# Attention scores and row maxima: four heads on 32-row tiles from two rounded 32-bit parts per number

## The chip, the cores and the metric

The kernel runs on the 8 NeuronCores of one Trainium2 chip (two dies of four cores). Every core works on two of the sixteen batch items (`B = 2`) and does not talk to the others. The metric is the device time of the slowest core, in microseconds.

## What is computed

One decoder layer in float32: causal self-attention over 256 tokens, cross-attention from the 256 tokens to 1601 context rows, and a mixture of 8 experts of which each token takes 2. There are 16 heads of size 8.

```python
B, S, SE, D, H, FF, E, K = (2, 256, 256, 128, 16, 512, 8, 2)   # the context has 1601 rows
def _attn(q_in, k_in, v_in, wq, bq, wk, bk, wv, bv, wo, bo, causal):
    Q = (q_in @ wq + bq).reshape(Bq, Sq, H, HD)
    Kp = (k_in @ wk + bk).reshape(Bq, Sk, H, HD)
    V = (v_in @ wv + bv).reshape(Bq, Sk, H, HD)
    scores = jnp.einsum('bqhd,bkhd->bhqk', Q, Kp) / jnp.sqrt(jnp.float32(HD))
    if causal:
        scores = jnp.where(mask, scores, -jnp.inf)
    a = jax.nn.softmax(scores, axis=-1)
    return jnp.einsum('bhqk,bkhd->bqhd', a, V).reshape(Bq, Sq, Dm) @ wo + bo
x = _layernorm(x + _attn(x, x, x, ..., True), ln1_g, ln1_b)
x = _layernorm(x + _attn(x, encoder_output, encoder_output, ..., False), ln2_g, ln2_b)
x = _layernorm(x + _moe(x, ...), ln3_g, ln3_b)
```

## The kernel before, in words

Every core runs five instruction streams (PE = TensorE, DVE = VectorE, ACT = ScalarE, POOL = GpSimd, SP = the queue that issues DMAs). One string, `ORDER`, is a list of some 900 small operations written out by a planner; each letter takes the next operation of one of the streams of `streams()`. Every engine goes through the same list, `PLAN`, and issues its own part of each operation, so the list is the order of each engine's queue, and semaphores tie the engines together.

**Heads and parts.** A head has only 8 numbers per token, and a product of bf16 numbers alone would be too coarse. So each number of Q and K is cut into three bf16 parts (`PARTS = 3`), and the six products of parts that matter (`TERMS = 6`, `Q_PARTS`, `K_PARTS`) are laid below one another as contraction rows: `HD * TERMS` = 48 rows and 3 rows (`MROWS`) for the maximum, 51 rows, on a tile of 64 partitions (`HROW = 64`). Two heads share the 128 partitions: `kx[b]`, `qx[b]`, `ks[b]` have 8 such pairs. `cut_q`, `cut_qk` (DVE), `k` (ACT, DVE, POOL) make the parts; `spread_rows` (lines 779 to 788) puts parts of queries and of self-attention keys onto their rows by small matmuls against a 0/1 matrix `sel`; the context's keys go to DRAM and back by DMA (`store_k`, `load_k`).

**Maxima.** The softmax subtracts the true row maximum. In cross-attention `half_maxima` computes, per head and 128 queries, the scores against 512 keys as one matmul into one PSUM bank of a ring of three (`LATE_RING`), and DVE reduces the bank to one column of `m_raw_c`. A group of 4 heads has 24 such banks and 2 banks with the last 65 keys of two heads each (26 in all, 208 over the kernel). `shift` (DVE, then POOL with 5 small operations) cuts the maximum into 3 bf16 parts in `m_part`; `shift_rows` transposes them (PE) and ACT copies them into the 3 maximum rows of `qx`, so that a later matmul gives score minus maximum.

**Scores, exponentials, sums.** A unit is one tile of 128 keys for 4 heads: `half_scores` is four matmuls of 256 columns into a slot of two banks (two slots), ACT takes the exponential of 1024 columns at once into `pt`, and `sums` multiplies it by the values: a float32 matmul per head on a quarter of the array's columns, four side by side, into `o_ps`. `teams` and `APART` cut the first and the last group of cross-attention into two teams of one pair of heads: the exponentials of the first team can start when half of the group's maxima are there.

**Self-attention** works the same way with a mask that is added by a matmul of full height (`identb`, `maskq`, `maskk`) ahead of the products, in `scores` and `maxima`.

**After attention** each batch item goes through `chain` (transpose, projection, layer norm), the routing, and the experts (`hidden`, `expert_out`): matmuls of rounded 32-bit operands (`F32R`), three per product, 256 columns each.

**Names in the profile.** One helper records almost everything, at line 285, so rows are told apart by tiles: `ps<-kx,qx` with 64x512 is a maximum's matmul, `ps<-qx,kx` with 64x256 a score's, `ps<-pt,vc` a sum's, `ps<-bf_consts` a mask's, `m_raw_c<-ps` DVE's maximum, `pt<-ps` ACT's exponential, `ps<-qk_part,sel` the spreading, `ps<-x_hi,w_lo` and the like the experts. A float32 matmul leaves two records, an `F32R` one leaves one.

Of the kernel before, what the change touches and what calls it, by code (L numbers as in the profile page):

```python
# [21 lines left out]
F32 = mybir.dt.float32  # L22
BF16 = mybir.dt.bfloat16
# [8 lines left out]
HD = D // H  # L32
P = 128
QT = S // P
NPAIR = H // 2
# [11 lines left out]
MCOLS = HROW + MROWS + 1  # L47
# [4 lines left out]
HALVES = ("scores0", "scores1")  # L52
HALVES_IN_TURN = ("scores1", "scores0")
# [6 lines left out]
KPAD = SE + SE % 2  # L60
FC = FF // P
BF16_ONES = float(np.frombuffer(np.uint32([0x3F803F80]).tobytes(), np.float32)[0])
# [25 lines left out]
APART = (("c", 0, 0), ("c", B - 1, HG - 1))  # L88


def teams(side, b):

    out = []
    for g in range(HG):
        out += [(g, 0, 1), (g, 1, 1)] if (side, b, g) in APART else [(g, 0, HPG // 2)]
    return out


TEAMS = {(side, b): teams(side, b) for side in "sc" for b in range(B)}


def units(side, b):

    out = []
    for n, (_, _, pairs) in enumerate(TEAMS[side, b]):
        tiles, step = (QT if side == "s" else KT), (2 if pairs == 1 else 1)
        out += [(n, tuple(range(k, min(k + step, tiles)))) for k in range(0, tiles, step)]
    return out


UNITS = {key: units(*key) for key in TEAMS}


def last_unit(side, b, n):

    return max(u for u, (team, _) in enumerate(UNITS[side, b]) if team == n)


def ends_team(op):
    name, side, b, u = op  # L120
    return last_unit(side, b, UNITS[side, b][u][0]) == u


def half_maxima_of(b, g, team):

    return KT + 1 if ("c", b, g) in APART and team[1] == 0 else 2 * KT
# [20 lines left out]
def maxima(groups):  # L147

    for side, b, i in groups:
        g, first, _ = TEAMS[side, b][i]  # L150
        if side == "c":
            begin = half_maxima_of(b, g, TEAMS[side, b][i - 1]) if first else 0
            yield from (("half_max", side, b, 2 * KT * g + n)
                        for n in range(begin, half_maxima_of(b, g, TEAMS[side, b][i])))
        else:
            yield from (("max", side, b, 3 * (g // 2) + k) for k in ((1 + g % 2,) if g % 2 else (0, 1)))
        yield ("shift", side, b, i)
# [7 lines left out]
def rows_of_shift(side, b, g):  # L165

    twice = side == "s" or (b, g) == (B - 1, len(TEAMS[side, b]) - 1)
    return ("shift_rows2" if twice else "shift_rows", side, b, g)


def streams():


    groups = [(side, b, g) for side in "sc" for b in range(B) for g in range(len(TEAMS[side, b]))]
    tiles = [(side, b, u) for side in "sc" for b in range(B) for u in range(len(UNITS[side, b]))]
# [5 lines left out]
        s=[("scores", *tile) for tile in tiles if tile[0] == "s"]  # L181
        + [(name, *tile) for tile in tiles if tile[0] == "c" for name in HALVES_IN_TURN],
        m=list(maxima(groups)),
        t=[rows_of_shift(*group) for group in groups],
        x=[("exp", *tile) for tile in tiles],
        y=[("o_copy", *group) for group in groups],
        u=[("sums", *tile) for tile in tiles],
# [3 lines left out]
        d=[("st_k", "c", 0, n) for n in range(NSL)] + [("ld_k", "c", 0, g) for g in range(HG)],  # L191
        e=[("st_k", "c", 1, n) for n in range(NSL)] + [("ld_k", "c", 1, g) for g in range(HG)],
        q=[("resid", "s", b, 0) for b in range(B)],
# [13 lines left out]
aaavmibikmmkrrmmrrmmmkktvdtmtssmmssuuxxxxtssmuuymxmymqxssmxxduumymuuyt000t00t00ssmxs00xvmks0yxuummmqvmmxmsxmmu  # L207
duytxxmmummssmmmksmummmuyxtmmmsssmmxyumssxxsmzz0mssmmmmuumxmdu11dmtexxmssssmmumkssmmuummxkdumssssmmyzzmxxumsss
smmummssxxmummx1mmssssm1xxummtummxxssmmussyxmmxxsxsuxmmssummussmssmummuup1mmssvssmssmme11uxuummxxssmmu1mssmmss
xmxutmssmuxxmssmmuummssssdyx1vvxxmmsseummuvmsssmmsuxx1msuxxmssxsmmxumummssssmmum1xssmumssmtumsmsuummmsxxsxuuym  # L210
sssexxxxxmmxsumssxmumsxmsumssmumssssmmdxuumxmssmussmmummssssxmmuutssmmuummwxxswsmuysxxsmmsxxsexuxmmssumssmmexe
eusmssswwmmumssmuumssmmxxuuxmmssssmmummss22xtuwwwm2ssmssmmuumssmmsusmmssummumssxwwxssxmmuummssmssmyuxxuxxxxxxm
ssmmuumxxmssssmmummmssu2twssm2uussxm2xmmwwsszummxssssuyuuss2mmmssxusxxxsmmxu2mmswssms2uumxxxss22tuussxxmssm2mu
xxxmwssussmmussuysmmmmsssuussus2suxx2xxsstussusswwcxxxussssyuxuss22uxssussc2222uuuxxx2y33h333h3hz3hhj33zz333hh
h3jhjh333hh33jj3hh3hjhhhj3hhjhhhhjjhjhhhjhhjhjjhooojooozzzzzzoooo
# [12 lines left out]
USES = dict(half_max=1, rows_q=2, rows_k=2, keys4=4, queries4=3, qk=2, v=1, k=1, val=1, max=2, shift_rows=1, shift_rows2=2, o_tok=1, o_t=1, proj=1, x_t=1, q=1, logit=1,  # L228
            comb_t=1, expert_out=1, sum_t=1)
def place(plan):  # L230


    at, used, ring, turn = {}, [0] * BANKS, EARLY_RING, 0
    for op in plan:
        if op[0] == "scores" and ring is EARLY_RING:
# [17 lines left out]
SLOT = numbered("scores", HALVES_IN_TURN[0], "hidden")  # L253
SUMS = numbered("sums")
GROUP = numbered("o_copy")
SPLIT = {op: n for n, op in enumerate(op for op in PLAN if op[0] in ("qk", "k", "q"))}
# [37 lines left out]
def decoder_layer(nc, a, out):  # L294
    with ExitStack() as ctx:  # L295
# [18 lines left out]
        bf16_consts = sb("bf16_consts", [P, 4, P], BF16)  # L314
        identb = bf16_consts[:, 0, :]
        maskq = bf16_consts[:, 1:2, :]
        maskk = bf16_consts[:, 2:4, :]
        sel = sb("sel", [P, 2, 2, PARTS, P], BF16)
        half = sb("half", [P, 1])
        zeros = sb("zeros", [P, BANK], BF16)  # L320
        negone = sb("negone", [P, 1])
# [7 lines left out]

        kx1 = sb("kx1", [P, NPAIR, KPAD], BF16)  # L330
        qx1 = sb("qx1", [P, NPAIR, S], BF16)
# [4 lines left out]
        m_raw = [sb(f"m_raw_c{p}", [P, 32]) for p in range(2)]  # L336
        m_late = sb("m_late", [P, 2, 2, HPG])
        mx = [sb(f"mx{p}", [P, QT, HPG]) for p in range(2)]
        m_top = sb("m_top", [P, QT, HPG], BF16)
        m_rest = [sb(f"m_rest{p}", [P, QT, HPG]) for p in range(2)]  # L340
        m_part = [sb(f"m_part{p}", [P, QT, HPG // 2, MCOLS], BF16) for p in range(2)]
        osb = sb("osb", [P, max(len(team) for team in TEAMS.values()), S])
# [31 lines left out]
        def pair_of(name, shape, dt=F32):  # L374
            return [(f"{name}{n}", shape, dt) for n in range(2)]

        early = layer(*pair_of("ks", [P, NPAIR, S], BF16), *pair_of("qk_part", [P, PARTS, 2 * S], BF16),
                      *pair_of("x_in", [P, QT, D]), *pair_of("xT", [P, S]), *pair_of("cq_part", [P, PARTS, S], BF16),
# [101 lines left out]
        def wait_shift(eng, side, b, g):  # L480

            rows = rows_of_shift(side, b, g)
            for j in range(USES[rows[0]]):
                wait_out(eng, rows, j)
# [1081 lines left out]
```

## Time and profile before

| | us |
|---|---|
| median of 3 runs | 269.81 (269.22 to 294.35) |
| the profiled execution | 272.5 |
| its span on the slowest core (5) | 270.9 |
| spans of the other seven cores | 266.7 to 267.3 |
| PE busy / DVE / ACT / POOL of the span | 252.9 / 221.4 / 201.3 / 116.9 |

The span runs from the first to the last instruction of the core; the profiled execution's own time is 1.6 us more than it. The slowest core has one stretch at half the TensorE clock near the start, and its span is some 4 us over the others'. A busy PE is not PE at its peak: the ends of matmuls are modelled, so the starts of successive matmuls tell more than the busy time.

### The profile page before, as it was taken

Reading aid. Unit: us, or ns where it says so; the run is one execution under the profiler, and the core shown is the slowest. Engines: PE = TensorE matmul, PEld = TensorE weight load, DVE = VectorE, ACT = ScalarE, POOL = GpSimd, SP = SyncE. Lnnn points to the kernel's source line nnn. Section 1 sums busy time; section 2 is a strip of 40 time slices with the busy share of each in tenths; the row PEclk is TensorE's granted clock in tenths of the full one; section 3 lists DMA queues with packets and bytes.
Section 4 is the critical chain, followed back from the end, with each engine's and each line's share of the span. In section 5 each row is a group of like instructions: output and inputs, shape, how many; then the busy total and the mean of one; then the engine's idle time right before and its main releaser. Section 6 shows DMA issues by size and latency. Waiting matters only on the chain.

```text
span 270.9 us, 7067 instructions; the slowest of 8 cores (266.7 to 270.9 us)
## 1 busy us (share of the span) xinstructions
PE 252.9 (93%) x2747; PEld 146.5 (54%) x2747; DVE 221.4 (82%) x466; ACT 201.3 (74%) x312; POOL 116.9 (43%) x199
## 2 busy tenths in 40 slices
PE   6579998999999999999999999999999899999994
PEld 2455655543443434454334363344432799999993
DVE  2839856679899999988899988989877396897885
ACT  3427764576668697988999878889999677996840
POOL 8008614363306531301001878659885067321342
PEclk9979999999999999999999999999999999999999
DMA  6932341015411587500000222303110310004001
GB/s 131 319 119 58 94 93 36 2 40 111 111 41 44 113 165 160 124 0 2 4 0 2 78 80 80 97 22 100 59 40 4 117 43 0 2 0 157 2 0 42
DMA packets 12769, 18.24 MB, mean 67 GB/s; under 512 B 2992, under 2 KB 6976, under 8 KB 12736
## 3 DMA queue, kind: packets, MB, share of 16 engines
q1 hardware_dynamic: 12592, 17.63, 24.7%
q8 instruction: 22, 0.36, 0.6%
q10 hardware_dynamic: 144, 0.16, 0.3%
q14 instruction: 11, 0.09, 0.2%
HBM read 15.05 MB, written 2.74 MB: 66 GB/s over the span
## 4 chain that ended last, share of the span: by engine, by line
PE 70%; DVE 16%; ACT 5%; DMA 4%; issue 2%; SPq 1%; POOL 0%; POOLq 0%; DVEq 0%
PE ps L285 70%; DVE m_raw_c L285 12%; DMA xT<-in_xt 4%; ACT pt L285 3%; DVE mx L285 1%; SPq L595 1%; DVE h_lo L285 1%; DVE fin L285 0%; DVE o_tok_s L285 0%; ACT qx L285 0%; ACT x1t L285 0%; DVE bst_e L285 0%; DVE rsum_s L285 0%; DVE rest_k L285 0%; POOLq L295 0%
## 5 line engine op out<-in xcount | busy, mean ns | idle before, releaser
L285 DVE TENSOR_REDUCE m_raw_c<-ps 128x1 f32<-128x512 f32 (+1 forms) x208 | 124.3, 663 | 10.4 <-PE ps L285 9.7
L285 ACT ACTIVATE pt<-ps 128x1024 f32<-128x1024 f32 (+2 forms) x122 | 115.2, 982 | 17.2 <-PE ps L285 15.8
L285 PE MATMUL ps<-pt,vc 128*9 128x256 f32 (+1 forms) x832 | 61.1, 381 | 0.3 <-ACT pt L285 0.2
L285 PE MATMUL ps<-kx,qx 64*128 64x512 bf16 (+1 forms) x256 | 59.2, 335 | 2.1 <-DVE m_raw_c L285 0.8
L285 PE MATMUL ps<-qx,kx 64*128 64x256 bf16 (+1 forms) x416 | 47.7, 272 | 0.5 <-ACT pt L285 0.3
L285 PEld LDWEIGHTS ps<-kx,qx 64*128 64x128 bf16 x256 | 18.5, 93 | 35.7 <-DVE m_raw_c L285 14.7
L285 POOL TENSOR_TENSOR m_top<-mx,one 128x8 bf16<-128x8 f32 (+1 forms) x18 | 3.6, 201 | 68.3 <-DVE mx L285 68.2
L285 PEld LDWEIGHTS ps<-qx,kx 64*128 64x128 bf16 (+1 forms) x416 | 20.4, 95 | 18.0 <-ACT pt L285 8.8
L285 ACT ACTIVATE ht<-ps,wc 128x256 f32<-128x256 f32 x64 | 25.8, 472 | 2.7 <-PE ps L285 2.1
L285 PEld LDWEIGHTS ps<-pt,vc 128*9 128x9 f32 (+1 forms) x832 | 15.0, 89 | 22.9 <-issue 13.7
L285 DVE TENSOR_TENSOR h_lo<-ht,h_hi 128x512 fp32r<-128x512 f32 x32 | 23.6, 756 | 3.0 <-ACT h_hi L285 2.6
L285 POOL TENSOR_TENSOR w_lo<-stage,w_hi 128x512 fp32r<-128x512 f32 x16 | 20.4, 1274 | 1.3
L285 POOL TENSOR_TENSOR acc<-acc,scaled 128x256 f32<-128x256 f32 x12 | 10.7, 890 | 21.3 <-DVE scaled L285 21.1
L285 POOL TENSOR_TENSOR w_hi<-stage,one 128x512 fp32r<-128x512 f32 x16 | 16.6, 1038 | 6.2 <-PE ps L285 3.9
L285 PE MATMUL ps<-x_hi,w_lo 128*128 128x256 f32 x64 | 18.5, 289 | 0.0
L285 PE MATMUL ps<-h_hi,w_lo 128*128 128x256 f32 x64 | 18.3, 285 | 0.0
L285 ACT COPY qx<-ps 3x512 bf16<-3x512 bf16 (+1 forms) x27 | 13.9, 516 | 5.7 <-PE ps L285 5.5
L285 PE MATMUL ps<-h_lo,w_hi 128*128 128x256 f32 x64 | 18.1, 283 | 0.0
L285 PE MATMUL ps<-x_lo,w_hi 128*128 128x256 f32 x64 | 18.1, 283 | 0.0
L285 PE MATMUL ps<-x_hi,w_hi 128*128 128x256 f32 x64 | 18.1, 283 | 0.0
L285 PE MATMUL ps<-h_hi,w_hi 128*128 128x256 f32 x64 | 18.1, 283 | 0.0
L285 ACT CAST h_hi<-ht 128x512 fp32r<-128x512 f32 x21 | 13.0, 621 | 6.3 <-PE ps L285 5.3
(163 smaller groups left out, 410.2 us busy)
## 6 DMA issues: line engine op xcount, KB each, us to landing
stage<-in_w SPq DMA_DIRECT2D x16, 256.0 KB, 2.8
kx<-ck_scr SPq DMA_DIRECT2D x16, 150.1 KB
ck_scr<-k_part SPq DMA_DIRECT2D x18, 128.0 KB, 2.4
comb_rows<-comb_scr SPq DMA_DIRECT2D x8, 256.0 KB, 3.8
kx<-ck_scr SPq DMA_DIRECT2D x16, 100.1 KB
ctx_t<-in_ctx SPq DMA_DIRECT2D x6, 256.0 KB, 9.1
kx<-ck_scr SPq DMA_DIRECT2D x16, 50.0 KB
rows<-in_rows SPq DMA_DIRECT2D x1, 512.0 KB, 8.7
```

The source lines that it names most:

```text
L285: instruction = op(*args, **kwargs)
L595: sp.dma_start(ctx_t[b][:, k0:k0 + kn], a["ctx"][b, :, k0:k0 + kn]).then_inc(ctx_in_sem[b][n], 16)
```

## The change

Each number of Q and K is now cut into two rounded 32-bit parts (`F32R`), with three products of parts: 24 rows and 2 maximum rows, 26 in all, on a tile of 32 partitions. Four heads share the 128 partitions, so `kx`, `qx`, `ks` have one block per group of four heads.

```diff
-TERMS = 6
-Q_PARTS = (0, 0, 0, 1, 1, 2)
-K_PARTS = (0, 1, 2, 0, 1, 0)
-RUNS = ((0, 3), (3, 2), (5, 1))
-PARTS = 3
-PT = 3
-MROWS = PARTS
+PARTS = 2
+Q_PARTS = (0, 1, 0)
+K_PARTS = (0, 0, 1)
+TERMS = len(Q_PARTS)
+MROWS = 2
+RUNS = ((0, 2, 0), (2, 1, 1))
-HROW = 64
+HROW = 32
+PT = 4
-APART = (("c", 0, 0), ("c", B - 1, HG - 1))
+def tiles_of_step(d):
+    return tuple(range(2 * d, min(2 * d + 2, KT)))
+def max_of(n):
+    block, at = divmod(n, HPG)
+    return (at + HPG // 2) % HPG, block
+SPREAD = 2
+FILLS = [(b, g) for b in range(B) for g in range(HG) if b or g >= SPREAD]
...
-        kx1 = sb("kx1", [P, NPAIR, KPAD], BF16)
-        qx1 = sb("qx1", [P, NPAIR, S], BF16)
+        kx1 = sb("kx1", [P, HG, KPAD], F32R)
+        qx1 = sb("qx1", [P, HG, S], F32R)
...
+            def scores_of_tile(op):
+                name, side, b, u = op
+                k, n = int(name[-1]), SLOT[op[1:]]
+                d, first = u // 2, HPG // 2 * (u % 2)
+                g = d // STEPS
+                kt = tiles_of_step(d % STEPS)[k]
+                if k == 0:
+                    if kt == 0 and first == 0:
+                        wait_shift(pe, "c", b, g)
+                    at_least(pe, exped, n - 1)
+                r = keys_in(kt)
+                for hd in range(2):
+                    own = head_rows(first + hd)
+                    last = mm(slot_banks(n)[0:r, hd, k * S:(k + 1) * S], kx[b][own, g, kt * P:kt * P + r],
+                              qx[b][own, g, :], start=True, stop=True)
+                if kt == tiles_of_step(d % STEPS)[-1]:
+                    last.then_inc(scored, 1)
+            def masks(op):
...
+                for hd in range(2):
+                    mm(slot_banks(n)[:, hd, 0:3 * P], identb, maskk, start=True, stop=False)
+            def scores(op):
...
+                for hd in range(2):
+                    own = head_rows(first + hd)
+                    mm(slot_banks(n)[:, hd, 0:P], ks[b][own, g, P:S], qx[b][own, g, P:S], start=False, stop=False)
+                for hd in range(2):
+                    own = head_rows(first + hd)
+                    last = mm(slot_banks(n)[:, hd, P:3 * P], ks[b][own, g, 0:P], qx[b][own, g, :], start=False, stop=True)
+                last.then_inc(scored, 1)
+            def sums(op):
...
+                    for k, kt in enumerate(tiles_of_step(d % STEPS)):
+                        r = keys_in(kt)
+                        for t in range(HPG):
+                            last = mm(o_ps[HROW * t:HROW * t + VC, :], vc[b][0:r, kt, g * HPG + t, :],
+                                      p[t // 2][0:r, t % 2, k * S:(k + 1) * S], start=(kt == 0), stop=(kt == KT - 1))
+            def half_maxima(op):
...
+                own = head_rows(t)
+                if block < QT * CHUNKS:
+                    qt, c = divmod(block, CHUNKS)
+                    last = mm(bank(op), qx[b][own, g, qt * P:(qt + 1) * P], kx[b][own, g, c * BANK:(c + 1) * BANK],
+                              start=True, stop=True)
+                else:
+                    for qt in range(QT):
+                        last = mm(bank(op)[:, qt * EVEN_REST:(qt + 1) * EVEN_REST], qx[b][own, g, qt * P:(qt + 1) * P],
+                                  kx[b][own, g, CHUNKS * BANK:KPAD], start=True, stop=True)
+            def spread_rows(dst, groups, part, which, width=S):
+                for k in range(PARTS):
+                    for n, g in enumerate(groups):
+                        own = slice(32 * g, 32 * (g + 1))
+                        last = mm(dst[n][:, 0:width], sel[own, which, k, :], part[own, k, :], start=(k == 0), stop=(k == PARTS - 1))
...
+                elif name == "shift_rows":
+                    mm(dst, ident_r[:, 1, :], qx[b][:, i, :], start=True, stop=False)
+                    pe.wait_ge(shift_step, 2 * (n + 1))
+                    mm(dst, m_part[n % 2][:, 0, :], first_q, start=False, stop=False)
+                    mm(dst, m_part[n % 2][:, 1, :], second_q, start=False, stop=True).then_inc(full(op), 1)
...
+            act.wait_ge(sel_in, 16)
+            cp(sel[:], sel_in_rows[:]).then_inc(sel_made, 1)
...
-                part1_of(op, r, 0, S)
-                dve.wait_ge(part1, before + 1)
-                part2_of(op, r, 0, S)
+                low_part(op, cq_part[b][:, 1, :], cq_part[b][:, 0, :], 0, S, "ca_bq")
...
-                elif name == "shift_rows2":
-                    wait_full(dve, op, 1)
-                    cp(*shift_of(op, 1, 1)).then_inc(emptied(op, 1), 1)
...
+            pool.wait_ge(ident_in, 16)
+            tt(ident_r[:, 1, :], ident[:], one[:].to_broadcast([P, P]), ALU.mult).then_inc(ident_r_made, 1)
...
+                elif name == "fill":
+                    pool.wait_ge(k_rows_in[b][i], 16 * HPG * len(RUNS))
+                    tt(kx[b][:, i, :], kx_in[FILLS.index((b, i)) % 2][:], one[:].to_broadcast([P, KPAD]), ALU.mult).then_inc(kx_made, 1)
...
-                    tt(top, m, plus, ALU.mult).then_inc(shift_step, 1)
-                    tt(part[0], m, minus, ALU.mult).then_inc(shift_step, 1)
-                    pool.wait_ge(shift_step, 5 * n + 1)
-                    tt(r, top, m, ALU.subtract).then_inc(shift_step, 1)
-                    tt(part[1], top, m, ALU.subtract).then_inc(shift_step, 1)
-                    pool.wait_ge(shift_step, 5 * n + 4)
-                    tt(part[2], r, part[1], ALU.subtract).then_inc(shift_step, 1)
+                    tt(high, m, plus, ALU.mult).then_inc(shift_step, 1)
+                    pool.wait_ge(shift_step, 2 * n + 1)
+                    tt(low, m, high.bitcast(F32), ALU.subtract).then_inc(shift_step, 1)
```

In words, what goes with it: the heads of a maximum go round 2, 3, 0, 1 and a group has 28 banks (24 of 512 keys, 4 with two times 66 columns), 224 in all. A step of cross-attention is two key tiles; its scores are taken for heads 0 and 1, then for heads 2 and 3, each into one slot of two banks with an exponential of 1024 columns (512 for the last, single tile), so a group has 14 exponentials; one `sums` serves the whole step. The two teams of the first and last group (`APART`) are gone. The masks of self-attention's scores are an operation of their own, ahead of the scores, and the maxima and scores of self-attention are taken two heads at a time. `sel` comes as bf16, with a third of its bytes, and ACT copies it to `F32R` at the start. The context's keys of groups 0 and 1 of the first item are spread by matmuls (`spread_k`, four slices, emptied by ACT and DVE); the other six groups still go through DRAM, as 32-bit numbers, into `kx_in`, from which POOL rounds them into `kx` (`fill`). The low parts of all keys are made by DVE in one operation (`cut_k`), and POOL's part in them is gone. `ORDER` is a new list throughout.

## Rows read from the trace of the kernel before

**Rows 1.** The page: engines' busy time, share of the span and instructions.
```profile
PE 252.9 (93%) x2747; PEld 146.5 (54%) x2747; DVE 221.4 (82%) x466; ACT 201.3 (74%) x312; POOL 116.9 (43%) x199
```

**Rows 2.** Windows: stretch and length, PE, PEld, DVE, ACT, POOL busy, clock, DMA.
```profile
15.00:55.60 40.60, 38.08 (x456) 22.99 (x456) 27.21 (x62) 25.26 (x45) 18.23 (x55) 0.96 0.22 54
55.60:200.50 144.90, 141.24 (x1636) 61.58 (x1634) 133.78 (x249) 120.91 (x156) 65.05 (x99) 1.00 0.28 67
```

**Rows 3.** The waits: who waited for whom, total, times, longest.
```profile
PEld ps L285 <- DVE m_raw_c L285: 17.6, 55, 0.6
...
DVE m_raw_c L285 <- PE ps L285: 9.7, 20, 2.0
```

**Rows 4.** Timeline of PE in cross-attention, start and length in us.
```profile
155.05 1.05 PE L285 MATMUL ps<-pt,vc 128*9 128x256 f32 x16
156.03 0.39 PE L285 MATMUL ps<-kx,qx 64*128 64x512 bf16 x1
156.04 0.49 PE L285 MATMUL ps<-qx,kx 64*128 64x256 bf16 x3
156.27 0.38 PE L285 MATMUL ps<-kx,qx 64*128 64x512 bf16 x1
156.37 0.27 PE L285 MATMUL ps<-qx,kx 64*128 64x256 bf16 x1
156.53 0.39 PE L285 MATMUL ps<-kx,qx 64*128 64x512 bf16 x1
156.84 1.05 PE L285 MATMUL ps<-pt,vc 128*9 128x256 f32 x16
```

**Rows 5.** Timeline at 139.7 us: DVE's maxima without a wait between them.
```profile
139.73 3.83 DVE L285 TENSOR_REDUCE m_raw_c<-ps 128x1 f32<-128x512 f32 x7
```

**Rows 6.** Window and groups by form: DVE's maxima from 55.6 to 200.5 us.
```profile
55.60:200.50 144.90, 125.46 (x218) 1.00 0.28 67
```

**Rows 7.** Groups by form: count, busy us, mean ns, idle before.
```profile
L285 DVE TENSOR_REDUCE m_raw_c<-ps 128x1 f32<-128x512 f32 x192 | 118.9, 683 | 8.3 <-PE ps L285 7.7
...
L285 DVE TENSOR_REDUCE m_raw_c<-ps 128x4 f32<-128x260 f32 x16 | 6.1, 421 | 2.0 <-PE ps L285 2.0
```

**Rows 8.** Timeline: spreading on four 32-row tiles, then on two.
```profile
7.91 1.49 PE L285 MATMUL ps<-qk_part,sel 32*128 32x256 bf16 x48 [1.82 <-DVE qk_part L285]
...
20.84 1.48 PE L285 MATMUL ps<-qk_part,sel 32*128 32x256 bf16 x24
```

**Rows 9.** Timeline of the experts: matmuls of rounded 32-bit numbers, each alone.
```profile
230.02 0.28 PE L285 MATMUL ps<-h_hi,w_lo 128*128 128x256 f32 x1
230.14 0.28 PE L285 MATMUL ps<-h_lo,w_hi 128*128 128x256 f32 x1
```

**Rows 10.** Timeline: weight loads for matmuls of only 8 columns.
```profile
221.91 0.52 PEld L285 LDWEIGHTS ps<-rw_sb,x2t 128*128 128x128 f32 x4 [0.50 <-ACT x2t L285]
```

**Rows 11.** Timeline of PE in self-attention.
```profile
32.45 0.39 PE L285 MATMUL ps<-bf_consts 128*128 128x256 bf16 x2 [0.35 <-ACT pt L285]
32.78 0.40 PE L285 MATMUL ps<-qx,ks 64*128 64x128 bf16 x8
33.11 0.39 PE L285 MATMUL ps<-bf_consts 128*128 128x256 bf16 x2
```

**Rows 12.** Timeline: the first maximum of cross-attention, the last one's reduction, the last exponentials.
```profile
55.65 2.56 DVE L285 TENSOR_REDUCE m_raw_c<-ps 128x4 f32<-128x260 f32 x5 [2.02 <-PE ps L285]
...
200.43 0.17 DVE L285 TENSOR_REDUCE mx<-m_raw_c 128x4 f32<-128x16 f32 x1
...
205.52 4.31 ACT L285 ACTIVATE pt<-ps 128x1024 f32<-128x1024 f32 x5
```

**Rows 13.** The chain that ended last (start, length, what): the last exponential.
```profile
208.33 1.04 ACT pt L285
```

**Rows 14.** Groups by form and DMA issues: POOL rounding 512 columns, and the identity's landing.
```profile
L285 POOL TENSOR_TENSOR w_hi<-stage,one 128x512 fp32r<-128x512 f32 x16 | 16.6, 1038 | 6.2 <-PE ps L285 3.9 <-DMA stage<-in_w 2.4
...
ident<-in_ident SPq DMA_DIRECT2D x1, 64.0 KB, 9.0
```

More of the change, by code:

```diff
@@ L80, with ends_group @@
 ROW = {name: n for n, name in enumerate(RNAMES)}
-APART = (("c", 0, 0), ("c", B - 1, HG - 1))
[L91 to L119, printed above, removed]
+def tiles_of_step(d):
[5 more added lines that the diff above has]
+FILLS = [(b, g) for b in range(B) for g in range(HG) if b or g >= SPREAD]
+def ends_group(op):
     name, side, b, u = op
-    return last_unit(side, b, UNITS[side, b][u][0]) == u
-def half_maxima_of(b, g, team):
-    return KT + 1 if ("c", b, g) in APART and team[1] == 0 else 2 * KT
+    return side == "s" or u % STEPS == STEPS - 1
 def chain(side, b):
@@ L180, in streams @@
         r=[(name, "s", 1, h) for h in range(HG // 2) for name in ("rows_k", "rows_q")],
-        s=[("scores", *tile) for tile in tiles if tile[0] == "s"]
-        + [(name, *tile) for tile in tiles if tile[0] == "c" for name in HALVES_IN_TURN],
+        s=scores,
+        n=[("mask", "s", b, u) for b in range(B) for u in range(2 * HG)],
         m=list(maxima(groups)),
-        t=[rows_of_shift(*group) for group in groups],
-        x=[("exp", *tile) for tile in tiles],
+        t=[("shift_rows", *group) for group in groups],
+        x=[("exp", side, b, 2 * d + n) for side, b, d in steps for n in range(2)],
         y=[("o_copy", *group) for group in groups],
-        u=[("sums", *tile) for tile in tiles],
+        u=[("sums", *step) for step in steps],
         z=[("warm", "z", 0, n) for n in range(WARM)],
@@ L234, in place @@
     for op in plan:
[L235 removed]
+        if op[0] == "mask" and ring is EARLY_RING:
             ring, turn = LATE_RING, 0
@@ new lines, in maxima @@
+                for j in range(2):
+                    open_bank(pe, op, j)
+                    mm(bank(op, j)[:, 0:3 * P], identb, maskq, start=True, stop=False)
+                if first == 0:
+                    wait_rows(pe, "s", b, g)
+                for j in range(2):
+                    own = head_rows(first + j)
+                    mm(bank(op, j)[:, 0:P], qx[b][own, g, 0:P], ks[b][own, g, 0:P], start=False, stop=False)
+                for j in range(2):
+                    own = head_rows(first + j)
+                    mm(bank(op, j)[:, P:3 * P], qx[b][own, g, P:S], ks[b][own, g, :], start=False, stop=True
+                       ).then_inc(full(op, j), 1)
@@ L837, in _ @@
                         last.then_inc(full(op, j), 1)
+                elif name == "spread_k":
+                    wait_parts(pe, ("k", side, b, i))
+                    part = k_part[:, :, even_slice(i)]
+                    if i == NSL - 1:
+                        pe.wait_ge(k_padded, 1)
+                    dst = [bank(op, g) for g in range(SPREAD)]
+                    for g, last in enumerate(spread_rows(dst, range(SPREAD), part, 1, part.shape[-1])):
+                        last.then_inc(full(op, g), 1)
                 elif name == "v":
```

591 lines of the change are left out of this document (223 added, 368 removed).

## The prediction

> **What bounds the kernel now.** I read the page's busy times first [rows 1]: PE 93%, DVE 82%, ACT 74%. No engine is alone, so I read by stage. The windows [rows 2] split the span at the first maximum of cross-attention (55.65) and at the reduction of the last ones (200.43) [rows 12]. In the 144.9 us between them PE is busy for 141.2, DVE for 133.8, ACT for 120.9: two engines look full. The waits go both ways [rows 3]: PE's weight loads wait 17.6 us for DVE to empty a bank, in 55 short waits, and DVE waits 9.7 us for PE in 20 longer ones.
>
> DVE's busy time flatters it. Seven maxima in a row take 3.83 us [rows 5]; one alone lasts 683 ns [rows 7], so the pitch is (3.83 - 0.68) / 6 = 0.525, and with the small ones between them 27 fit into 15 us; I take 0.545. The 512-column maxima then need 192 x 0.545 = 104.6. The 16 maxima of 260 columns last 421 ns alone [rows 7]; less the 0.14 that overlaps, 0.28 each, 4.5 in all. The window's maxima are busy 125.5 with their ten small reductions [rows 6], so all else on DVE there is 133.8 - 125.5 = 8.3, and the reductions are 1.9. Saturated, DVE would need 119.3 of 144.9 us: 25.6 us are lost, more than the waits show.
>
> They are lost to PE, as its timeline shows [rows 4]. Sixteen sum records (two key tiles of four heads) hold it from 155.05 to 156.03, 0.98 us. Three maxima and four scores hold it from 156.03 to 156.84, 0.81 us. A score of 256 columns streams for 0.107 and a maximum for 0.213 at the full clock of 2.4 GHz. With two row tiles, the tile that has two of the three maxima needs 2 x 0.213 + 2 x 0.107 = 0.64; the rest, some 0.1 us (0.17 here with the start), passes each time PE goes from tiles of half height to full height and back, before the next matmul starts.
>
> **The change part by part.**
>
> *Row tiles.* Are four 32-row tiles really at work together? The spreading answers for bf16 [rows 8]: on four tiles 48 matmuls take 1.49 us, on two tiles 24 take 1.48. Less the last one's latency of 0.27, that is 25 and 50 ns per matmul of 256 columns: four run side by side. In the new steps scores of heads 0 and 1 run while maxima run on heads 2 and 3. Stretch of rows 4 redone: the fullest tile has one maximum and two scores, 0.43, instead of 0.64.
>
> *32-bit operands.* The trace has rounded 32-bit matmuls only at full height, in the experts: 0.12 us from start to start at 256 columns [rows 9], against the 0.109 of a bf16 one. The extra is the weight load: loads of 128 columns of 32-bit weights follow each other at (0.52 - 0.19) / 3 = 0.11 us even when the matmul has only 8 columns [rows 10]. So each row tile has a pitch of 0.12 for a score and 0.216 for a maximum, and after every change of mode the first load, 0.1 us, stands open. Whether loads into different row tiles overlap is not in the trace for 32-bit weights; for bf16 they must, at 25 ns per matmul [rows 8]. Bounds for a score's matmul in company: 0.03 (four overlap) to 0.112 (none do). I take overlap, the nearer row being the one with 32-row tiles.
>
> The Trainium skill, TensorE: Matmul & The Clock Gate, Weight-path perf modes, says that fast weight load is on only for 128 weights and an input that is not FP32. That agrees with rows 8 and 10, and it speaks against this change: it is the ground of the second rival below.
>
> *PE per step of two key tiles* (52 steps before the last partial ones): before, 8 scores 0.43, 4 maxima 0.43 if they pair, sums 0.86, four changes of mode 0.4: 2.1 us, and 2.3 to 2.5 where a maximum runs alone. After: scores 0.48 with the maxima beside them, one open load 0.1, sums 0.86, three changes 0.3: 1.75. Counted in the two lists, the changes of mode from the first cross maximum to the last sum fall from 216 to 157, 59 x 0.095 = 5.6 us of it. DVE needs 4.3 maxima, 2.2 us, per step. PE is then no longer what DVE waits for.
>
> *DVE.* 192 maxima as before; 32 of 132 columns at about 0.15 (scaled from 260 and 512) instead of 16 at 0.28: +0.3. Low parts of keys for item 1 come to it (about 3 x 0.6 = 1.8), a query cut loses 0.7, eight wider reductions: in the window +1.1 in all.
>
> *The start.* PE sets the way to the first cross maximum: busy 38.1 of 40.6 us [rows 2]. Self-attention gets longer: masks now cover 384 columns for two heads (0.32 us per operation, 31 operations before that point), products of 128 and 256 columns 0.24, open loads 0.1. Without changes of mode: before, masks and products of 12 maxima and 12 score units 10.5 us (a mask pair of 256 columns with its change 0.33, eight products 0.33 [rows 11]); after, 16 maxima, 15 masks, 14 scores 17.2 and loads 3.0: +9.7. A 128-column product of 32-bit numbers isn't in the trace: from 0.053 (its columns) to 0.22 (a float32 one, two records of 0.11); at the upper end +3. Back come: spreading with 4 matmuls instead of 12 per operation, less the new `spread_k`, -1.2; shift rows -0.6; two more groups of sums +1.3; 61 changes instead of 54, +0.7; scores that pair into four tiles -2; idle PE in this stage, shorter since POOL needs 2 operations for a maximum and not 5, -2. Sum +5.9, I take +6, between 0 and +12. POOL's first shift stands behind the identity, which lands 9.0 us after its issue [rows 14]; PE's wait for `xT` of item 1 stood at the same place, so no term.
>
> *POOL.* Six `fill` of 1602 columns at 1.04 per 512 [rows 14], 3.3 us each, stand in the queue ahead of shifts. A shift has the next group's maxima, 14 us, as its cover; without it each costs up to 3.3. ACT loses some 10 us of small copies and casts; it isn't late anywhere, except below.
>
> *The tail.* Before, 8.9 us pass from the last maxima's reduction to the end of the last exponential (200.43 to 208.33 + 1.04) [rows 12, 13], since half the last group had been started. Now all 14 exponentials of the last group come behind its last maximum: reduction, POOL, transposing, copy, first scores 2.0, then 12 x 0.93 + 2 x 0.5 = 12.2 (0.93 is the pitch of ACT in such runs; five take 4.31 with a short one [rows 12]). 14.2 against 8.9: +5.3.
>
> *Sum.* +6.0 (start) + 1.1 (DVE's work) - 17.6 (of the 25.6 lost, 8 stay: a saturated stretch loses nothing, the chains of layer norm and routing on DVE's queue lose some) + 5.3 (tail) = -5.2. Behind it the experts are as before. The profiled execution of 272.5 becomes 267.3; it stood 2.7 above the median, so the median becomes 264.6; I say 265.
>
> **The rivals.** (1) *The relief doesn't arrive, the tail does.* DVE keeps its 25.6 us, because the list puts the waits (a slot for the exponential, a shift, a chain) where PE's queue stands still for other reasons. For: DVE's waits are only 20, for PE's order, not its load. Against: PE's 141 of 144.9. Then +6 + 1.1 + 5.3 = 12.4: 282. It decides as soon as less than half of the 25.6 comes back. (2) *Weight loads of 32-bit rows don't overlap between row tiles.* Then 416 scores, 192 maxima and 64 short ones cost 672 x 0.112 = 75 us of PE where they cost 46 if paired and some 60 as they run: +15 to +29, less 5.6, on a full PE, with start and tail: about 294. By the page named above this is the case if its load path is one for all rows. (3) *PE falls behind nowhere and the start costs nothing*: 0 + 1.1 - 22 + 5.3: 254.
>
> The skill's page TensorEngine Tiling, Key Properties, has different tiles load weights and multiply in parallel, and changes of tiling mode drain the engine. The first is against rival 2, the second agrees with the 0.1 us of rows 4.
>
> **Chances and range.** Forecast, with 258 to 271 as its own range: 0.55. Rival 1: 0.2, rival 2: 0.1, rival 3: 0.15. The range is 256 to 283: it leaves out rival 2 and the ends. A measurement of this kernel tells about 2% (264.4, 275.2) from no change. Faster: 0.15 + half of the forecast 0.28 = 0.43. Slower: 0.1 + 0.16 of rival 1 = 0.26, a little more for a start at its upper end: 0.27. Same: 0.30.
>
> **What would show it.** Right: first cross maximum at 59 to 64 us; between there and the last reduction DVE takes under 131 us; PE idle there, loads of `qx,kx` in four row tiles 3 to 10 ns apart; last exponential 14 us behind the last reduction. Wrong: starts of 32-row matmuls 0.11 apart (rival 2); DVE's stretch still over 140 us (rival 1); first maximum before 56 us (start).

## The result, and the profile after

The kernel after takes 357.1 us (median of 4 runs, 355.4 to 360.7) against 269.9: 1.321 times as long, with a 95% interval of 1.316 to 1.326. The forecast was 265, its range ended at 283, and the dearest rival stood at 294. Medians are over all executions, ratios and their intervals over those in which neither die was slowed, so the two can differ by a per cent or two.

The page of the kernel after: busy times (they answer to [rows 1]), then three lines of the 40 slices.

```profile
PE 326.0 (92%) x2541; PEld 189.4 (53%) x2541; DVE 222.3 (63%) x475; ACT 192.1 (54%) x306; POOL 100.6 (28%) x129
...
PE   6899899989899999999998999889799998999994
...
DVE  3553564575866556475567879777955006699784
...
PEclk9999999676755555555556989757755699999998
```

PE's share looks as in [rows 1]. The line PEclk tells why that means little: from the eighth slice on TensorE runs at half its clock (the level of 1.2 GHz, not 2.4) for most of cross-attention. Windows of the kernel after, cut at the first cross maximum (60.95 us) and at the end of the last one (273.1), for [rows 2]:

```profile
15.00:60.95 45.95, 43.15 (x391) 25.83 (x390) 22.38 (x56) 26.92 (x56) 8.23 (x23) 1.00 0.22 70
60.95:273.10 212.15, 197.69 (x1439) 96.62 (x1443) 145.70 (x285) 104.37 (x133) 55.91 (x56) 0.63 0.12 35
273.10:355.20 82.10, 74.25 (x657) 61.68 (x649) 46.87 (x116) 55.32 (x109) 31.64 (x34) 0.94 0.13 43
```

The stretch of the maxima grew from 144.9 to 212.2 us, 67 of the 84 us by which the span grew. Its mean clock of 0.63 is 2 x 0.37 x 212.2 = 157 us at half. Its waits, for [rows 3]:

```profile
DVE m_raw_c L269 <- PE ps L269: 58.4, 52, 2.4
```

DVE waits 58 us for PE where it waited 9.7: PE has become the bound, and by its clock. Where does the clock fall? In every window line from here on, what follows the length and the busy time (x count) is the clock, then the DMA share and GB/s. First PE's sums alone (tile `vc`), in the kernel before at 86 us, then in the kernel after.

```profile
86.00:93.00 7.00, 2.15 (x32) 1.00 0.46 102
```

```profile
86.00:93.00 7.00, 0.00 (x0) 0.97 0.26 73
93.00:100.00 7.00, 0.00 (x0) 0.51 0.17 61
...
222.00:226.00 4.00, 0.55 (x12) 1.00 0.21 66
226.00:236.00 10.00, 4.09 (x36) 0.51 0.17 54
...
250.00:254.00 4.00, 0.62 (x8) 0.95 0.40 128
```

A stretch with hardly any sums, in which PE runs maxima and scores on its row tiles, comes ahead of each of these falls (no sums from 86 to 93; 12 records from 222 to 226, 8 from 250 to 254). The sums are by far the most matmuls of full height in cross-attention. From the first cross maximum to the first sum 18 us pass in the kernel before (55.65 to 73.6) and 41 in the kernel after (60.95 to 102.2). In these 41 us the clock falls three times, at about 62, 76 and 93 us, and comes back at about 69 and 86 without a sum. Ahead of the second return PE had other work of full height, the context's projections, as the groups by form from 76 to 86 us show:

```profile
L269 PE MATMUL ps<-wc,ctx_t 128*128 128x128 f32 x20 | 5.3, 441 | 0.0
```

One more difference between the lists stands in the same place: the old one has eight matmuls of full height over zeros there (four at 70.4, four at 84.2 us), the new one has none before 294 us. No run here sets these eight apart; e4 below has them and falls all the same.

The Trainium skill, TensorE: Matmul & The Clock Gate, HAM oscillation, has TensorE fall back to half in kernels whose bursts of matmuls are broken by waits. The trace agrees in part. PE is busy for 92% of the span by the page of the profile, but it does stand for a while ahead of the falls at 76, 226 and 254 us (all of PE's work):

```profile
72.00:76.00 4.00, 2.74 (x10) 1.00 0.81 244
222.00:226.00 4.00, 2.86 (x32) 1.00 0.21 66
250.00:254.00 4.00, 3.24 (x25) 0.95 0.40 128
```

So this trace alone can't tell lower matmuls from short stops. The experiment e4 below can.

What the forecast said of the row tiles was right: they work together. PE's matmuls, then its weight loads, in the kernel after in a stretch at full clock:

```profile
217.55 0.30 PE L269 MATMUL ps<-kx,qx 26*128 26x66 f32 x2
217.56 0.38 PE L269 MATMUL ps<-qx,kx 26*128 26x256 f32 x2
```

```profile
217.55 0.19 PEld L269 LDWEIGHTS ps<-kx,qx 26*128 26x128 f32 x2 [0.43 <-issue]
217.56 0.18 PEld L269 LDWEIGHTS ps<-qx,kx 26*128 26x128 f32 x2
```

Maxima (`kx,qx`) and scores (`qx,kx`) are on different row tiles. Their loads of 32-bit rows, like their matmuls, start 10 ns apart and last 0.18 us: they overlap, and the second rival is out.

### The profile page after: what moved, and what is told of

Same layout as the page of the kernel before. It is cut to its first block, busy times and chain, and to the rows that moved or that the text cites. A ratio compares the mean times of both kernels' runs of the same rounds, so it can differ in the third digit from the quotient of the medians.

```text
span 355.2 us, 6487 instructions; the slowest of 8 cores (344.7 to 355.2 us)
## 1 busy us (share of the span) xinstructions
PE 326.0 (92%) x2541; PEld 189.4 (53%) x2541; DVE 222.3 (63%) x475; ACT 192.1 (54%) x306; POOL 100.6 (28%) x129
## 4 chain that ended last, share of the span: by engine, by line
PE 70%; DVE 15%; ACT 6%; DMA 3%; issue 2%; POOL 2%; SPq 1%; POOLq 0%; DVEq 0%
PE ps L269 70%; DVE m_raw_c L269 8%; ACT pt L269 3%; DMA ident<-in_ident 2%; DVE h_lo L269 2%; DMA comb_rows<-comb_scr 1%; SPq L552 1%; POOL acc L269 1%; ACT qx L269 1%; DVE h_hi L269 1%; DVE xn_c L269 1%; DVE scaled L269 0%; DVE k_part L269 0%; DVE mx L269 0%; ACT k_part L269 0%
## 5 line engine op out<-in xcount | busy, mean ns | idle before, releaser
L269 DVE TENSOR_REDUCE m_raw_c<-ps 128x1 f32<-128x512 f32 (+1 forms) x224 | 128.9, 627 | 59.1 <-PE ps L269 58.4
L269 PE MATMUL ps<-kx,qx 26*128 26x512 f32 (+1 forms) x256 | 93.7, 576 | 10.4 <-DVE m_raw_c L269 8.1
L269 PE MATMUL ps<-pt,vc 128*9 128x256 f32 (+1 forms) x832 | 84.2, 540 | 0.0
L269 PE MATMUL ps<-qx,kx 26*128 26x256 f32 (+1 forms) x416 | 74.8, 433 | 4.2 <-ACT pt L269 3.8
L269 PEld LDWEIGHTS ps<-kx,qx 26*128 26x128 f32 x256 | 45.6, 254 | 49.3 <-issue 22.7
L269 PEld LDWEIGHTS ps<-qx,kx 26*128 26x128 f32 (+1 forms) x416 | 45.5, 254 | 24.1 <-ACT pt L269 12.2
L269 POOL TENSOR_TENSOR m_part<-mx,one 128x8 fp32r<-128x8 f32 x16 | 3.4, 211 | 145.1 <-DVE mx L269 115.4
L269 PEld LDWEIGHTS ps<-pt,vc 128*9 128x9 f32 (+1 forms) x832 | 20.7, 107 | 37.3 <-issue 32.6
L269 DVE TENSOR_REDUCE mx<-ps 128x3 f32<-128x384 f32 x32 | 16.2, 551 | 17.8 <-PE ps L269 17.8
L269 ACT CAST qx<-ps 128x256 fp32r<-128x256 f32 x30 | 10.5, 374 | 16.7 <-PE ps L269 16.7
```

The costliest lines, as they stand in the source:

```text
L269: instruction = op(*args, **kwargs)
```

## Experiments

Three theories were set against each other: the height of the tiles that work (A), the 32-bit operands (B), the new list's stops and light stretches (C, later D). For each kernel the table gives the stretch from the first to the last cross maximum of its slowest core (of e4, core 3), its mean clock, and the time at half, 2 x (1 - clock) x stretch.

| kernel | time, us | ratio to before (95%) | stretch, us | clock | at half, us |
|---|---|---|---|---|---|
| before | 269.9 | 1 | 144.8 | 1.00 | 0 |
| after (32-bit, 26 rows) | 357.1 | 1.321 (1.316 to 1.326) | 212.2 | 0.63 | 157 |
| e1: 32-bit, 32 rows | 350.4 | 1.294 (1.283 to 1.305) | 198.3 | 0.69 | 123 |
| e8: 32-bit, 64 rows | 335.4 | 1.230 (1.219 to 1.242) | 178.4 | 0.89 | 39 |
| e2: bf16, 26 rows | 317.4 | 1.171 (1.164 to 1.179) | 175.3 | 0.77 | 81 |
| e14: bf16, 32 rows | 312.8 | 1.156 (1.149 to 1.163) | 169.4 | 0.81 | 64 |
| e15: bf16, 64 rows | 311.6 | 1.153 (1.145 to 1.160) | 167.5 | 0.90 | 34 |
| e10: 32-bit, maxima on 128 rows | 366.5 | 1.35 (of medians) | 213.4 | 0.86 | 60 |
| e5: wide sums | 362.5 | 1.337 (1.329 to 1.345) | 213.1 | 0.63 | 158 |
| e4: before, 33 rows | 283.1 | 1.034 (1.025 to 1.043) | 156.6 | 0.89 | 34 |

**e1, 32 rows instead of 26.**

```diff
-        def head_rows(t, n=ROWS):
+        def head_rows(t, n=HROW):
```

> The kernel after, but each head's products run over all 32 rows of its row tile instead of 26 (the six more rows hold zeros in qx, so nothing of the result changes and no instruction is added). Theory A (the clock falls because matmuls of 26 rows, mostly two row tiles at a time, leave most of the array unused): a part of the half-clock time goes, mean granted clock up from 0.77 to 0.80-0.90, time 320 to 345 us. Theory B (the rounded 32-bit operands of these matmuls bring the clock down, whatever their rows) and theory C (it is TensorE's short stops in the new order of the list): clock and time as in the kernel after, 357 us.

350.4 us: 6.7 us less than after, the intervals apart, with not an instruction added and 34 us less at half clock. The stretch is 14 us shorter; the slowest core of e1 had its first maximum 8 us later (69.0 us, clock 0.83 ahead of it), so less is left in the time. The direction is theory A's, the size smaller than it said.

**e4, the kernel before with 33 rows.**

```diff
-                return slice(HROW * hd, HROW * (hd + 1))
+                return slice(HROW * hd, HROW * hd + 33)
```

> The kernel before with each head's maxima and scores over 33 of its 51 rows, still bf16 on tiles of 64 rows in the old order (rows 33 to 50 of each head, the products of the lower parts, are left out, so the scores are coarser). Theory A: the clock falls in the cross-attention stretches that have few sums, mean granted clock 0.80 to 0.95, time 280 to 330 us. Theories B and C: the clock stays at 1.0 and the time at 270 us, as before.

Nothing of the change is in this kernel: bf16, the old tiles, the old list. Fewer rows alone made it 3.4% slower. Nor did PE stand more: here are its work and clock from 52 to 60 us, about the first cross maxima, on core 3 of e4 and then on core 3 of the kernel before.

```profile
52.00:60.00 8.00, 7.82 (x70) 0.79 0.35 76
```

```profile
52.00:60.00 8.00, 7.51 (x75) 1.00 0.42 95
```

PE is busier than before, and its clock falls. With this, stops as the one cause (theory C) are out; they may still add to it in the new list. The falls on this core come between 52 and 112 us, where the old list has few sums; from there on, with the same 33 rows, it stays at full clock. Spans and clocks of e4 by core, of one die:

```profile
core 0: 268.1 us, clock 1.000
core 1: 274.5 us, clock 0.961
core 2: 269.3 us, clock 0.985
core 3: 278.9 us, clock 0.939
```

The core that kept its clock takes 268.1; core 3 has 2 x 0.061 x 278.9 = 34 us at half and takes 10.8 more: 0.32 us per us at half. After against e1 gives (212.2 - 198.3) / (157 - 123) = 0.41. I take 0.3 to 0.4.

**e2, bf16 operands.**

```diff
-        kx1 = sb("kx1", [P, HG, KPAD], F32R)
-        qx1 = sb("qx1", [P, HG, S], F32R)
+        kx1 = sb("kx1", [P, HG, KPAD], BF16)
+        qx1 = sb("qx1", [P, HG, S], BF16)
...
-                    mm(dst, ident_r[:, 1, :], qx[b][:, i, :], start=True, stop=False)
+                    mm(dst, ident_b[:], qx[b][:, i, :], start=True, stop=False)
```

> The kernel after with kx, qx and ks in bf16 instead of rounded 32-bit, list and row tiles unchanged: parts are rounded to bf16, so scores are computed more coarsely than the reference asks. Theory A (little of the array in use): the clock stays at half as long as in the kernel after, 345 to 360 us. Theory B (32-bit operands): the clock is back above 0.95 and the time at 262 to 280 us. Theory C (order, stops): as in the kernel after, 350 to 360.

317.4 us, between the theories: B alone doesn't explain it (81 us are still at half), A alone neither (the rows are the same, and 76 us less are at half). Its weight loads take half as long. PEld's timeline of e2, where a load in the kernel after lasts 0.18:

```profile
140.64 0.09 PEld L269 LDWEIGHTS ps<-qx,kx 26*128 26x128 bf16 x2 [0.43 <-ACT pt L269]
140.65 0.10 PEld L269 LDWEIGHTS ps<-kx,qx 26*128 26x128 bf16 x2
```

**e3, e9: matmuls over zeros behind the sums.** Before the maximum or score that follows a sums, one (e3) or two (e9, with 32 rows) of:

```diff
+                    for k in range(1 if fed else 0):
+                        mm(bank(op)[:, 0:512], zeros[:, 0:P], zeros[:, 0:512], start=(k == 0), stop=False)
```

> The kernel after with one matmul of full height and width over 512 columns of zeros (bf16) behind each cross-attention sums, into the bank that the next maximum or score fills (about 70 of them; nothing of the result changes). It costs 0.21 us at the full clock, 0.43 at half. Theory A: the clock stays up for most of cross-attention, mean above 0.9, time 275 to 310 us although work is added. Theory B: clock as in the kernel after, time 357 + 70 x 0.43 x some 0.7 = 370 to 385. Theory C: the stops stay, clock as after, 365 to 385.

> The kernel after with products over 32 rows and, behind each of 62 cross-attention sums, two matmuls of full height and width over 512 columns of zeros each (0.43 us at full clock, 27 us in all, about the time that TensorE would have left over in a step if DVE set its pace). Theory A'': granted clock from 0.84 (one such matmul) up to 0.90-1.0, time 280 to 340 us. Theory C: the clock stays at 0.80 and the time grows by 62 x 0.86: 380 to 400.

e3: 354.7 us, its ratio to before 1.292 (1.281 to 1.302); e9: 353.2 us, ratio 1.298 (1.286 to 1.310). Seven of the eight cores of e3 have 96 to 105 us of the stretch at half (the slowest 138), where the kernel after has 128 to 157; all cores of e9 have 50 to 85, where e1 has 119 to 123. Work of full height raises the clock, as A says and C does not. By the ratios one such matmul behind each sum gained some 2% on the kernel after, as much as the 32 rows did; two of them on top of the 32 rows gained nothing. Both were put beside the sums and not where they are missing.

**e5, e6: wide sums.**

```diff
-                            last = mm(o_ps[HROW * t:HROW * t + VC, :], vc[b][0:r, kt, g * HPG + t, :],
+                            first = VC * (g * HPG + t)
+                            m = min(HROW, VC * H - first)
+                            last = mm(o_ps[HROW * t:HROW * t + m, :],
+                                      vc[b][0:r, kt].rearrange("p h c -> p (h c)")[:, first:first + m],
```

> The kernel after, but each matmul of the cross-attention sums has up to 32 columns of weights instead of 9: the 9 of its head and those of the heads behind it, whose products fall on PSUM rows that nobody reads. No instruction more, nothing of the result changes; the streams are as long, only the loads have more columns. Theory A' (the clock follows how much of the array works, rows times columns: the 32-row run showed 7 us for the rows of the scores alone): sums go from 36 to up to 128 columns of 128 on all rows, so the clock stays up once the first sums have come, mean granted clock above 0.93, time 265 to 295 us; the rest of the forecast's terms is then seen at full clock. Theory A'' (only rows in use count, not columns): no change, 350 to 360. Theory C (stops of the order): no change.

> The wide sums and the products over 32 rows together. Theory A': both add up; 3 to 8 us faster than wide sums alone, granted clock nearer to 1.0. Theory A'': as 32 rows alone, 350 us. If the wide sums alone already bring the clock to 1.0: equal to them within 2 us.

e5: 362.5 us, its clock 0.63 as after; the 5 us more lie ahead of the stretch, whose first maximum comes at 67.6 us against 60.95. e6, with 32 rows: 350.7, near e1, but its four runs spread from 344 to 357, so it says little. Theory A' (rows times columns) fell: more columns of weights do nothing for the clock, more rows do.

**e8, e10: more rows.**

```diff
-        def head_rows(t, n=ROWS):
-            return slice(HROW * t, HROW * t + n)
+        def head_rows(t):
+            return slice(2 * HROW * (t // 2), 2 * HROW * (t // 2 + 1))
```

For e10, in `half_maxima` alone: `own = slice(0, P)`.

> The kernel after, list and 32-bit operands unchanged, but every score and maximum runs over the 64 rows of its pair of heads, on one of two tiles of 64 rows as in the kernel before (both heads' products are added, so scores are not those of one head). Theory A'' (the clock follows the rows that run at a time): 64 rows where one matmul runs alone, not 26, so the clock is above 0.93 for most of the span; two heads of a pair no longer run side by side, which costs some 10 to 20 us at full clock: 275 to 300 us. Theory B (it is the 32-bit operands): clock 0.75 to 0.85 as before, and slower still than 357: 360 to 400. Theory C (order): the same as B.

> The kernel after with the cross-attention maxima alone over all 128 rows (the four heads of a group are added, so the maxima are not those of one head); scores stay on 26 of 32 rows. Theory A'': the stretches with maxima only, where the clock falls first, are now full height, so the clock is above 0.93; the maxima run beside nothing and change the mode more often, 192 x 0.216 = 41 us of TensorE that cannot overlap: 280 to 310 us. Theory B: clock 0.75 to 0.85, 370 to 420 us.

e8: the 32-bit operands and the new list with the old tile height have 39 us at half instead of 157, so B is not the main cause of the clock. But the time was 335, not 275 to 300: with the clock nearly back, the stretch still took 178. e10 has 60 us at half on its slowest core and 16 to 33 on the seven others, yet their stretches still take 198 to 204 us, and the time is 366.5: maxima that run beside nothing cost at least what their clock returns.

**e11, e12, e13: zeros where the list is light.** Ahead of maxima, up to three matmuls over 512 columns of zeros wherever the list has gone long without sums: 141 of them (e11; e13 with bf16), 343 (e12).

```diff
+                    for k in range(FILL[op]):
+                        mm(bank(op), zeros[:, 0:P], zeros[:], start=(k == 0), stop=False)
```

> The kernel after with 141 matmuls of full height and width over 512 columns of zeros (0.21 us each at full clock, 30 us in all), put only where the list has many maxima and scores and few sums in a row: 62 places, half of them among the maxima of the first cross-attention groups, where TensorE waits for DVE anyway; nothing of the result changes. Theory D (the clock falls in the stretches of the new list that have maxima and scores on row tiles and no sums, and once at half the 26-row steps keep it there): the stretches fed are no longer light, granted clock above 0.93 against 0.77, time 285 to 310 us. Theory B (32-bit operands alone): clock 0.75 to 0.85, 370 to 390 us.

> The same with 343 such matmuls (73 us of TensorE at full clock) in 136 places, a change of mode at each. Theory D: the clock is at 1.0 all through, but TensorE is now the bound: 320 to 350 us. If less filling already keeps the clock, this one is 25 to 40 us slower than it. Theory B: clock below 0.9, over 400 us.

> The 141 matmuls over zeros in the kernel with kx, qx and ks in bf16 (scores coarser than the reference asks, as said of that kernel). Theory D: clock above 0.95, 270 to 290 us, some 10 us under the 32-bit kernel with the same filling, since a load of bf16 rows takes 0.09 us where one of 32-bit rows takes 0.18. If 32-bit operands cost nothing but the clock: equal to it.

396, 419 and 346 us: misses, all three. The clock did follow. PE in e12, then in the kernel after, over the maxima of the first group and behind them:

```profile
83.00:93.00 10.00, 10.00 (x44) 1.00 0.15 35
93.00:100.00 7.00, 6.75 (x37) 1.00 0.23 78
100.00:110.00 10.00, 9.58 (x44) 1.00 0.12 48
114.00:130.00 16.00, 16.00 (x67) 0.50 0.27 88
```

```profile
83.00:93.00 10.00, 8.93 (x43) 0.83 0.26 76
93.00:100.00 7.00, 6.66 (x29) 0.51 0.17 61
100.00:110.00 10.00, 9.08 (x67) 0.50 0.31 82
```

The stretch with the zeros stays at full clock from 83 to about 114 us; the 16 us behind it are at half, though PE is busy for all of them and zeros are among its work. What I had not priced is the place. Timeline of PE in e12:

```profile
160.64 0.82 PE L269 MATMUL ps<-zeros 128*128 128x512 bf16 x3
161.39 0.49 PE L269 MATMUL ps<-kx,qx 26*128 26x512 f32 x1
161.81 0.82 PE L269 MATMUL ps<-zeros 128*128 128x512 bf16 x3
```

From start to start a lone maximum holds PE for 161.81 - 161.39 = 0.42 us, twice its 0.213 of streaming. A change of mode on either side and an open 32-bit load would make it up; the trace doesn't part them.

**e14, e15: bf16 with 32 and with 64 rows.** The edits of e2 with those of e1 and of e8.

> kx, qx and ks in bf16 (scores coarser, as said) and every product over all 32 rows of its tile instead of 26. If the rows in use count in bf16 as they did for 32-bit operands (7 us of 357): 5 to 12 us faster than 26 rows in bf16 (317), 305 to 312 us, less time at half clock than its 100 us. If only the operand type counts: 317 within 3.

> The new list with bf16 operands on the old geometry: every score and maximum over the 64 rows of its pair of heads (the two heads are added, so scores are not those of one head). If rows in use and the operand type together bring the clock down: hardly any half clock left (under 30 us, against 54 with 32-bit operands and 64 rows), 275 to 295 us; what remains over the 270 of the kernel before is then the new list's own cost (start and tail). If the new list's stretches without sums bring it down by themselves: still 50 us at half, 300 to 320 us.

e14: 312.8, 17 us less at half than e2. e15: 311.6, where 34 us stay at half and the last case of its expectation comes nearest: even with the old type and the old height the new list has stretches at half. Where these stretches lie tells two causes apart. All of PE's work before the first sum and behind it, in the kernel after, then in e15:

```profile
60.95:102.00 41.05, 37.79 (x151) 0.68 0.25 76
102.00:191.00 89.00, 84.93 (x625) 0.50 0.06 18
```

```profile
61.90:102.00 40.10, 35.87 (x151) 0.68 0.27 77
102.00:191.00 89.00, 83.67 (x953) 0.99 0.10 31
```

Before the first sum the two are alike: some 26 us are at half in both, and that is the new list's share. Behind it, with PE busy alike, bf16 on 64 rows goes back to full clock and the 32-bit operands on 26 rows stay at half for 89 us on end. No kernel here beats the one before, and none is in sight: e14's 312.8 less 0.4 x 64 is still 287.

## Why the prediction was wrong

**The clock: an assumption that was never a term.** Every time of PE was worked out at 2.4 GHz, as [rows 2] showed before (1.00). 157 us at half at 0.3 to 0.4 us each are 47 to 63 of the 83.8 us by which the stretch is over its forecast of 128.4; without them it would take 149 to 165. e1, e4, e8, e14 and e15 show that the rows in use set a good part of it, e2 that at 26 rows the operand type sets as much, e5 that the columns don't, and e4 that neither the operand type nor the new list nor more stops are needed. That light stretches of the list start the falls rests on the pattern in the windows, on e12, and on e15 beside the kernel before; no run changed the list alone.

**"DVE lost time 25.6 to 8": the time to be won was mis-sized.** The first step of the prediction, that DVE's busy time flatters it, was wrong, and on a misread row. The seven maxima of [rows 5] carry the name of their widest form; groups by form of the kernel before, from 139.83 to 143.5 us, show what they were:

```profile
L285 DVE TENSOR_REDUCE m_raw_c<-ps 128x1 f32<-128x512 f32 x5 | 3.2, 684 | 0.0
L285 DVE TENSOR_REDUCE m_raw_c<-ps 128x4 f32<-128x260 f32 x2 | 0.8, 420 | 0.0
```

Five of 512 columns and two of 260. Ten of 512 alone stand in DVE's timeline of e14:

```profile
135.87 6.10 DVE L269 TENSOR_REDUCE m_raw_c<-ps 128x1 f32<-128x512 f32 x10
```

That is (6.10 - 0.68) / 9 = 0.60 from start to start, 0.08 of each overlapping the next, and not 0.545. [rows 7] had said so: 118.9 us busy for 192 maxima is 0.62 each, where I let 104.6 stand for them. DVE's floor before was 192 x 0.60 + 16 x 0.34 + 1.9 + 8.3 = 131, so 14 us were lost to PE, not 25.6; the 17.6 that were to come back weren't there.

How much was lost at full clock after the change can be read from groups by form of stretches at 1.00; first 51.0 us of e1 (168.5 to 219.5), then 62.8 us of e14 (115.2 to 178.0):

```profile
L269 DVE TENSOR_REDUCE m_raw_c<-ps 128x1 f32<-128x512 f32 x65 | 40.6, 683 | 2.8 <-PE ps L269 2.7
L269 DVE TENSOR_REDUCE m_raw_c<-ps 128x2 f32<-128x130 f32 x12 | 3.0, 291 | 0.6
```

```profile
L269 DVE TENSOR_REDUCE m_raw_c<-ps 128x1 f32<-128x512 f32 x89 | 55.1, 682 | 3.2 <-PE ps L269 2.9
L269 DVE TENSOR_REDUCE m_raw_c<-ps 128x2 f32<-128x130 f32 x16 | 3.6, 288 | 0.7 <-PE ps L269 0.7
```

At 0.60 and 0.21 (0.29 less the same overlap) the maxima of e1 need 41.5 us, and all else that DVE does there takes 4.3: 5.2 of 51.0 are lost, 10%. In e14 it is 56.8 + 1.5, so 4.5 of 62.8, 7%. Before it was 14 of 144.8, 10%. These are one stretch of one core each, picked for their clock, so they only suggest that four row tiles in bf16 bring a little and that the 32-bit operands take it away again. In pairs: at 64 rows and nearly the same clock, 32-bit (e8) takes 178.4 and bf16 (e15) 167.5. Of those 11 us at most 2 are the clock (39 against 34 us at half); the rest is the type's own price, which I had put at 0.1 us per change of mode and then let PE be "no longer what DVE waits for".

**"DVE's work +1.1": +8 beside the maxima.** In the stretch DVE is busy for 145.7, against 133.8 [rows 2]; the maxima and their reductions take 129.6 of it, all else 16.1 against 8.3, among it work that the new list puts behind the first maximum. DVE's floor is now 192 x 0.60 + 32 x 0.21 + 1.7 + 16.1 = 140, where the forecast had 128.4 with 8 lost, so 120. That is 20 of the 83.8 us; the clock is 47 to 63; what is left, 1 to 17, is time lost to PE beyond the 8.

**"The start +6": on its point by luck, wrong as a stage.** First cross maximum at 60.95 us (forecast 61.7, bounds 59 to 64). But both ends of that comparison are the slowest core of their run. In the kernel before this core lies some 4 us behind the others, with a stretch at half clock near the start: its first maximum is at 55.65, those of the seven others at 51.2 to 52.1. In the kernel after it is the one core with a clock of 1.00 up to there; the seven others come to 63.2 to 66.7 at clocks of 0.87 to 0.95. At full clock the start grew by some 9 us, not 6, and on most cores by 11 to 15. Besides, the list moved context projections and the end of self-attention behind it: the first 52 maxima take from 60.9 to 116.7 us, against 35.0 before. Some 40 of these 56 us are at half clock (0.64), but e15 with a clock of 0.73 there needs 50 too.

**"The tail +5.3": +10.3.** ACT's timeline of the kernel after:

```profile
276.00 1.08 ACT L269 ACTIVATE pt<-ps 65x512 f32<-65x512 f32 x2
278.19 1.02 ACT L269 ACTIVATE pt<-ps 128x1024 f32<-128x1024 f32 x1 [1.11 <-PE ps L269]
...
283.55 3.77 ACT L269 ACTIVATE pt<-ps 128x1024 f32<-128x1024 f32 x4 [1.31 <-PE ps L269]
287.50 4.85 ACT L269 ACTIVATE pt<-ps 128x1024 f32<-128x1024 f32 x6 [0.18 <-PE ps L269]
```

The last exponential ends 19.2 us behind the last maximum (292.35 - 273.1), against 14.2 forecast. The first one of the group starts after 5.1, not 2.0, behind two of the group ahead; from there it takes 14.2, not 12.2, of which 1.5 are waits for PE.

**The rivals.** Rival 1 (relief absent, tail present) describes what is left without the clock; its 282 was too low, since it too counted DVE's work as +1.1: 60.95 + 149 to 165 + 82.1 + 1.6 gives 294 to 310. Rival 2 (loads don't overlap) is out; its 294 stood near the low end of its own terms, which add up to 292 to 306. Nothing in the range covered a clock that falls.

Open: why bf16 at 26 rows has only half as long at half clock as 32-bit at 26 (81 us against 157), while at 64 rows they are alike. A slower step at half clock would also be a lighter one and so hold itself down; that was argued, not tested. Nor was the changed kernel run with a list of its own that spreads the sums, or with the old list's eight matmuls over zeros.

## What to carry to other kernels

A change that makes matmuls lower (fewer contraction rows, more row tiles) or gathers them apart from the full-height ones can lose TensorE's clock, and on a kernel near PE's limit that outweighs what it saves: price the change at either level, and look at what is left running in its lightest stretch. Zero rows up to the tile's edge cost nothing and gave back 5 to 7 us here. Matmuls over zeros gave some 2% once, behind the sums (e3), nothing on top of the zero rows (e9), and cost far more than they gave among the maxima (e11 to e13). Compare the same core or all cores: the slowest core of one run and that of another can have lost their time in different places. Before a gain is read off as "lost time", count the forms in the row that gives the pitch: a merged row of seven maxima, two of them short, made 14 us of lost time into 25.6.

## What the hardware showed that was not expected

- The granted clock followed the rows in use: 33 rows instead of 64 in an otherwise unchanged kernel took it from 1.00 to between 0.939 and 0.985 on three of the four cores shown; up to 32 columns of weights instead of 9 did nothing (0.63 in both).
- It fell within 8 us of which PE was busy for 7.82 (e4, core 3, from 52 us), and stayed at half through 16 us of which PE was busy for 16.00 (e12).
- Weight loads of 32-bit rows into different row tiles overlap, yet each lasts 0.18 us where one of bf16 lasts 0.09.
